# Rows of a recurrence summed behind their own chunk's solve, a value bias added after attention, and score tiles taken in pairs

**Trace summary.** The page is one execution under the profiler, slowest core; times in us unless marked ns, Lnnn a source line. Parts: engine busy times, 40 slices in busy tenths (PEclk is TensorE's granted clock), DMA queues, the critical chain, the costliest instruction groups (busy, mean ns, idle before and its releaser), DMA issues.

```text
span 614.9 us, 11602 instructions
## 1 busy us (share of the span) xinstructions
PE 418.3 (68%) x4846; PEld 252.0 (41%) x4846; DVE 419.0 (68%) x867; ACT 189.0 (31%) x351; POOL 194.4 (32%) x228
## 2 busy tenths in 40 slices
PE   5999999999996433287891790747948667313555
PEld 2666233333332122146671450634625435312552
DVE  6400877777732786642898559589898898985755
ACT  3111066666673001142775243211121111100101
POOL 4830020000000000000589726933675296153000
PEclk9655899999997585598996556565656656655667
DMA  6999910000006200000000000000000000000000
GB/s 234 256 287 173 186 41 2 2 1 3 2 1 252 91 1 0 1 1 0 2 3 1 2 1 0 3 1 1 3 1 2 3 1 1 2 0 0 2 0 9
DMA packets 9917, 24.14 MB, mean 39 GB/s; under 512 B 746, under 2 KB 5994, under 8 KB 9482
## 3 DMA queue, kind: packets, MB, share of 16 engines
q1 hardware_dynamic: 9866, 23.41, 14.1%
HBM read 16.59 MB, written 6.82 MB: 38 GB/s over the span
## 4 chain that ended last, share of the span: by engine, by line
PE 48%; DVE 39%; ACT 5%; issue 4%; POOL 4%; POOLq 0%; DVEq 0%; ACTq 0%
PE banks L687 7%; PE banks L673 6%; DVE Qf L1679 5%; PE banks L632 4%; PE banks L630 3%; PE banks L649 3%; DVE u1T L1664 3%; DVE wqk L1682 3%; PE banks L1024 3%; PE banks L1039 2%; PE banks L904 2%; PE banks L1002 2%; DVE arena L1673 2%; PE banks L1014 2%; PE banks L706 2%
## 5 line engine op out<-in xcount | busy, mean ns | idle before, releaser
L1338 DVE TENSOR_REDUCE mx<-banks 128x2 f32<-128x1024 f32 x64 | 77.2, 1222 | 53.3 <-PE banks L649 51.6
L1103 ACT ACTIVATE PT<-banks 128x512 f32<-128x512 f32 x128 | 76.5, 597 | 49.1 <-PE banks L673 44.9
L687 PE MATMUL banks<-PT,arena 128*32 128x128 f32 x1024 | 55.2, 284 | 1.2 <-ACT OT L1096 1.2
L673 PE MATMUL banks<-Qst,arena 128*128 128x256 bf16 x256 | 50.1, 277 | 3.9 <-DVE Qst L1353 3.9
L494 POOL TENSOR_TENSOR ctxT<-arena 128x256 f32<-128x256 f32 x16 | 11.6, 731 | 109.0 <-ACT arena L1163 108.3
L992 PE MATMUL banks<-cst,early 128*128 128x128 f32 x28 | 7.8, 434 | 46.1 <-DVE early L1673 46.1
L1039 PE MATMUL banks<-arena,cst 128*128 128x224 f32 (+1 forms) x64 | 16.2, 430 | 28.7 <-POOL arena L320 21.8
L1586 DVE SCALAR_TENSOR_TENSOR arena<-banks,wa1s,arena 128x254 f32<-128x254 f32 (+2 forms) x72 | 30.9, 474 | 4.4 <-ACT arena L1192 3.4
L478 POOL MEMSET arena<- 128x1280 f32 x1 | 1.2, 1170 | 102.7 <-PE banks L687 102.7
L687 PEld LDWEIGHTS banks<-PT,arena 128*32 128x32 f32 x1024 | 21.7, 108 | 27.6 <-issue 26.5
L310 POOL TENSOR_TENSOR arena<-arena 128x192 f32<-128x192 f32 x7 | 5.2, 744 | 78.6 <-DVE arena L1690 66.3
(11 more groups left out here) (376 smaller groups left out, 993.4 us busy)
## 6 DMA issues: line engine op xcount, KB each, us to landing
arena<-k_parts_dram SPq DMA_DIRECT2D x6, 768.0 KB
ctxT<-ctxT_dram SPq DMA_DIRECT2D x4, 512.0 KB, 6.2
arena<-ctx_dram SPq DMA_DIRECT2D x1, 2048.0 KB, 7.7
arena<-w_a_dram SPq DMA_DIRECT2D x1, 2048.0 KB, 12.3
k_parts_dram<-arena SPq DMA_DIRECT2D x4, 384.0 KB, 3.9
arena<-k_parts_dram SPq DMA_DIRECT2D x4, 384.0 KB
k_parts_dram<-arena SPq DMA_DIRECT2D x1, 1536.0 KB, 14.0
k_parts_dram<-arena SPq DMA_DIRECT2D x4, 256.0 KB, 3.9
```

What stands on the lines that cost most here:

```text
L673: m = pe.matmul(banks[:, 4 + n % 2, 256 * i:256 * (i + 1)], Kst[:, pair, SK * b + P * k:SK * b + P * (k + 1)], Qst[:, pair, :, b, :], star ...
L687: m = pe.matmul(banks[32 * j:32 * (j + 1), 6, 0:P], V0[:, v:v + 32], PT[:, n % 4, P * j:P * (j + 1)], start=(k == 0), stop=(k == KT - 1))
L1103: act.activation(PT[:, n % 4, :], banks[:, 4 + n % 2, :], ACT.Exp).then_inc(s["probs"], 1)
L1338: dve.tensor_reduce(mx[:, m // 8, 2 * (m % 8):2 * (m % 8) + 2], banks[:, 2 * (m % 2):2 * (m % 2) + 2, :], AX_X, ALU.max).then_inc(s["max_r ...
```

**Timings so far.**

| what | before |
|---|---|
| time, median of 3 runs (lowest to highest) | 615.28 us (614.71 to 615.48) |
| profiled execution, its own time / its span | 616.67 us / 614.9 us |
| PE busy | 418.3 us (68%) |
| DVE busy | 419.0 us (68%) |
| ACT busy, POOL busy | 189.0 us (31%), 194.4 us (32%) |
| the chain that ended last: PE, DVE, ACT, POOL, issue | 48%, 39%, 5%, 4%, 4% |
| 17 to 50 us (values): PE busy, granted clock, DMA | 33.0 of 33 us, 0.56, 256 GB/s |
| 50 to 64 us: PE busy, granted clock | 13.3 of 14 us, 0.50 |
| 150 to 180 us (attention): PE busy, granted clock | 28.3 of 30 us, 1.00 |
| 430 to 560 us (chunks): DVE, PE, POOL busy, granted clock | 115.2, 75.7, 68.6 of 130 us, 0.57 |

**Task.**

```python
# layer 0, cross attention: 16 heads of 8, 2048 keys
q, k, v = xn @ Wq.T + bq, ctx @ Wk.T + bk, ctx @ Wv.T + bv
p = softmax(q @ k.T / sqrt(8))            # for each head
x = x + (p @ v) @ Wo.T + bo
# layer 1, mixer: for each head a state S (64 x 64), token by token
#   S is decayed by a[t] (a sigmoid for each value channel), then corrected by the delta rule:
#   u[t] = beta[t] * (v[t] - k[t] @ S);  S = S + outer(k[t], u[t]);  o[t] = q[t] @ S
# 128 tokens are done as 8 chunks of 16, each chunk as 4 blocks of 4 tokens
```

**Change tried.** The value bias leaves the projection and is added by ScalarE, as a column, to the turned attention output. The attention loop takes tiles in pairs: two scores, then two weighings; the maxima are turned at tile 12 of a group instead of 15. In the mixer the turned solution is copied in whole rows of 128 and read by the products with a step of 128 elements. A chunk's output rows are weighed and summed right behind its own solve: VectorE weighs the three row groups, GpSimd the block's own ones, and GpSimd's finishing of a chunk moves from after the following chunk's sum to after that chunk's weighing.

```diff
--- before.py
+++ after.py
@@ -37,7 +37,7 @@
 C, C_N = columns(("ident", P), ("causal", P), ("head_of", H), ("cos", 8), ("sin", 8), ("first8", 8),
                  ("lanes", P), ("mean", P), ("q_scale", 1),
                  ("head_in4", 4))
-WX0, WX0_N = columns(("q", P), ("k", P), ("v", P), ("o", P), ("bq", 1), ("bk", 1), ("bv", P), ("bo", P))
+WX0, WX0_N = columns(("q", P), ("k", P), ("v", P), ("o", P), ("bq", 1), ("bk", 1), ("bv", 1), ("bo", P))
 WA0, WA0_N = columns(("qkvb", 400), ("o", P), ("bb", H), ("bo", P), ("scale", P))
 WF0, WF0_N = columns(("sig", 64), ("cw1", 32), ("cb1", 1), ("cw2", 2), ("table", 193), ("knots", 8), ("temp", 1),
                      ("oscale", 1), ("gamma", P), ("beta", P))
@@ -63,11 +63,11 @@
         XN = sb("XN", [P, B, P])
         XT = sb("XT", [P, B * P])
         ctxT = sb("ctxT", [P, B * SK])
-        early = sb("early", [P, WX0_N + WA0_N + WF0_N + WX1_N])
+        early = sb("early", [P, max(2496, WX0_N + WA0_N + WF0_N + WX1_N)])
         wx0 = early[:, 0:WX0_N]
         wa0 = early[:, WX0_N:WX0_N + WA0_N]
         wf0 = early[:, WX0_N + WA0_N:WX0_N + WA0_N + WF0_N]
-        wx1 = early[:, WX0_N + WA0_N + WF0_N:]
+        wx1 = early[:, WX0_N + WA0_N + WF0_N:WX0_N + WA0_N + WF0_N + WX1_N]
         wa1s = sb("wa1s", [P, WA1S_N])
         wf1 = sb("wf1", [P, WF1_N])
         small = sb("small", [P, 256])
@@ -231,7 +231,8 @@
         Qflat = Qst[:, :, :, :, :].rearrange("p a h b q -> p (a h b q)").bitcast(F32)
         abc = Qflat[:, 0:1024].rearrange("p (b n) -> p b n", b=B)
         S1d = Qflat[:, 1024:2048].rearrange("p (b n) -> p b n", b=B)
-        DUt = work[:, 0:1024]
+        DUo = work[:, 0:1024].rearrange("p (i l) -> p i l", i=8)
+        DUt = work[:, 0:1024].rearrange("p (i l) -> p l i", i=8)
 
         Ap = early[:, 2304:2496].bitcast(BF16).rearrange("p (i part n) -> p part n i", i=8, part=3)
         Ares = early[:, 1792:1920].rearrange("p (n i) -> p n i", i=8)
@@ -569,31 +570,34 @@
             pool.wait_ge(s["a1_gq"], 8)
             plink(own_weights(0))
             pool.wait_ge(s["a1_inv0"], 1)
+            def finish_rows(c):
+
+                pool.wait_ge(s["a1_sum"], c + 1)
+                plink(decay_rows(pool, c))
+                i = add_rows(pool, c)
+                if c >= 1:
+                    plink(i)
+                    pool.wait_ge(s["a1_skT_read"], c)
+                    i = add_state(pool, c)
+                i.then_inc(s["a1_o"], 1)
+
             for c in range(NC):
-                if c + 1 < NC:
-
-                    if c >= 1:
-                        pool.wait_ge(s["a1_rhs"], c)
-                    pool.tensor_tensor(np1.rearrange("p (b i) t -> p b i t", b=B),
-                                       preq[:, :, c + 1, 0:CH].rearrange("p (b i) t -> p b i t", b=B),
-                                       nb[:, :, None, CH * (c + 1):CH * (c + 2)].to_broadcast([P, B, 8, CH]), ALU.mult
-                                       ).then_inc(s["a1_np"], 1)
+                if c == NC - 1:
+                    finish_rows(c - 1)
                 pool.wait_ge(s["a1_u"], c + 1)
+                if c == NC - 1:
+                    weigh_rows(pool, c, 1)
+                    weigh_rows(pool, c, 2).then_inc(s["a1_pq"], 1)
+                    break
                 if c >= 1:
-
                     pool.wait_ge(s["a1_sum"], c)
-                    plink(decay_rows(pool, c - 1))
-                    i = add_rows(pool, c - 1)
-                    if c >= 2:
-                        plink(i)
-                        pool.wait_ge(s["a1_skT_read"], c - 1)
-                        i = add_state(pool, c - 1)
-                    i.then_inc(s["a1_o"], 1)
-                if c < NC - 1:
-                    weigh_own(pool, c)
-                for R in (1, 2, 3) if c < NC - 1 else (1, 2):
-                    i = weigh_rows(pool, c, R)
-                i.then_inc(s["a1_pq"], 1)
+                weigh_own(pool, c).then_inc(s["a1_pq"], 1)
+                pool.tensor_tensor(np1.rearrange("p (b i) t -> p b i t", b=B),
+                                   preq[:, :, c + 1, 0:CH].rearrange("p (b i) t -> p b i t", b=B),
+                                   nb[:, :, None, CH * (c + 1):CH * (c + 2)].to_broadcast([P, B, 8, CH]), ALU.mult
+                                   ).then_inc(s["a1_np"], 1)
+                if c >= 1:
+                    finish_rows(c - 1)
                 if c % 2 == 0 and c + 2 < NC:
 
                     invert(pool, plink, c // 2 + 1).then_inc(s["a1_inv"], 1)
@@ -627,10 +631,8 @@
                     pe.wait_ge(s["v_done"], c - 1)
                 for i in range(4):
                     k = 4 * c + i
-                    pe.matmul(banks[:, 4 + c % 2, P * i:P * (i + 1)], ctxT[:, P * k:P * (k + 1)], wx0[:, WX0["v"]],
-                              start=True, stop=False)
-                    m = pe.matmul(banks[:, 4 + c % 2, P * i:P * (i + 1)], cst[0:1, C["causal"]], wx0[0:1, WX0["bv"]],
-                                  start=False, stop=True)
+                    m = pe.matmul(banks[:, 4 + c % 2, P * i:P * (i + 1)], ctxT[:, P * k:P * (k + 1)], wx0[:, WX0["v"]],
+                                  start=True, stop=True)
                 m.then_inc(s["v_psum"], 1)
 
             def max_scores(m):
@@ -713,20 +715,22 @@
             turn_max(0)
             max_scores(9)
             keep_busy(2)
-            for n in range(N):
+            for n in range(0, N, 2):
                 g, k = divmod(n, KT)
                 score(n)
                 if n < 4:
-                    keep_busy(2, 7)
-                if n % 2 == 0 and n + AHEAD < N:
+                    keep_busy(4, 7)
+                if n + AHEAD < N:
                     max_scores((n + AHEAD) // 2)
-                if k == KT - 1 and g + 1 < NG:
+                score(n + 1)
+                if k == 12 and g + 1 < NG:
                     turn_max(g + 1)
-                if n >= 3:
-                    weigh(n - 3)
-                if k == 5 and g >= 1:
+                if n >= 2:
+                    weigh(n - 2)
+                    weigh(n - 1)
+                if k == 4 and g >= 1:
                     turn_out(g - 1)
-            for n in range(N - 3, N):
+            for n in range(N - 2, N):
                 weigh(n)
             turn_out(NG - 1)
 
@@ -950,7 +954,7 @@
                             for hp in range(2):
                                 i = pe.matmul(banks[64 * hp:64 * hp + 64, 4 + b, 64 * blk:64 * blk + 64],
                                               kN[rows, P * blk + 64 * hp:P * blk + 64 * hp + 64],
-                                              DUt[rows, 512 * hp + 64 * blk:512 * hp + 64 * blk + 64],
+                                              DUt[rows, 64 * hp + 8 * blk:64 * hp + 8 * blk + 8, :],
                                               start=(c == 1 and blk == 0), stop=(blk == 7))
                     i.then_inc(s["a1_ds"], 1)
 
@@ -1101,16 +1105,13 @@
                 if n >= 4:
                     act.wait_ge(s["pv"], n - 3)
                 act.activation(PT[:, n % 4, :], banks[:, 4 + n % 2, :], ACT.Exp).then_inc(s["probs"], 1)
-                if k == 2 and g >= 1:
+                if k == 1 and g >= 1:
                     copy_out(g - 1)
             copy_out(NG - 1)
 
-            def copy_attT(n):
-                act.wait_ge(s["attT_psum"], n + 1)
-                act.activation(attT[:, :, :].rearrange("p b t -> p (b t)"), banks[:, 7, P:3 * P], ACT.Copy
-                               ).then_inc(s["attT_ready"], 1)
-
-            copy_attT(0)
+            act.wait_ge(s["attT_psum"], 1)
+            act.activation(attT[:, :, :].rearrange("p b t -> p (b t)"), banks[:, 7, P:3 * P], ACT.Identity,
+                           bias=wx0[:, WX0["bv"]]).then_inc(s["attT_ready"], 1)
 
 
             copy_xT(1)
@@ -1258,7 +1259,7 @@
                 copy_k(c, 1)
 
                 act.wait_ge(s["a1_xdT"], c + 1)
-                act.activation(DUt[0:64, :].rearrange("p (l i) -> p i l", i=8)[:, 0:8:2, :],
+                act.activation(DUo[0:64, 0:8:2, :],
                                banks[0:64, 2, :].rearrange("p (i l) -> p i l", i=4), ACT.Copy
                                ).then_inc(s["a1_dut_act"], 1)
                 act.wait_ge(s["a1_sk"], c + 1)
@@ -1692,9 +1693,12 @@
 
             def sum_output(c):
 
-                dve.wait_ge(s["a1_pq"], c + 1)
+                if c == NC - 1:
+                    dve.wait_ge(s["a1_pq"], c + 1)
                 for R in (1, 2, 3):
                     i = sum_rows(c, R)
+                if c < NC - 1:
+                    dve.wait_ge(s["a1_pq"], c + 1)
                 return i
 
             def read_state(c):
@@ -1729,9 +1733,6 @@
                     steps.settle()
                     link(dve.tensor_tensor(got, got, cumq[:, :, c, R, 0:4], ALU.mult))
                     link(dve.tensor_tensor(own, got, y[:, :, 4 * R:4 * R + 4], ALU.add))
-                    if R == 3 and c == NC - 1:
```

(15 more changed lines are left out.)

**After the run.** New time over old: 0.8995, so faster.

The changed kernel takes 553.93 us (median of 4 runs, 551.51 to 555.77) against 615.38 us (614.71 to 617.18) measured beside it. The ratio is 0.8995, with a 95% interval of 0.8955 to 0.9035. It is 61 us faster; I had forecast 39 us.

What follows compares the result with a forecast made beforehand. TensorE was taken to bound the value projection and attention loop, VectorE the recurrence. The terms gave 615.3 - 21.5 - 6 - 13 = 574.8 us, stated as 576 us, between 566 and 588 us.

Steps and rivals of the forecast that it cites:

- 21.5 us for the values: Value projection, bound by TensorE: without the bias products some 30 of 32 tiles save about 21.5 us in all.
- 6 us for the attention loop: Attention loop, bound by TensorE: 3.9 us from the group-start wait and perhaps 2 us from fewer product changes, together 6 us.
- 13 us for the recurrence: Recurrence, bound by VectorE: 12 us over six chunks, plus 3 us at the last, less 2 us in the first.
- the stage ends near 39 us: Value projection: with the bias products gone and about 21.5 us saved, the stage ends near 39 us.
- the keys: After the value stage: keys, issued at 26 us, land before its end at about 250 GB/s, so the gain stays.
- The wait at the start of a group: Attention loop: turning the maxima at tile 12 takes away the wait at a group's start, 3.9 us.
- perhaps 2 us: Attention loop: two score tiles and two weighings in a row change the kind of product less often, perhaps 2 us.
- 4 us a chunk as freed in the solves: Recurrence: GpSimd's weighings hold up the next solve by about 4 us a chunk; moving them behind the same chunk's solve frees this.
- about 1 us as sticking out behind them: Recurrence: VectorE's row weighings, perhaps 3.5 us, less 0.5 us from the denser copy, exceed its 2.39 us wait by about 1 us.
- the danger: Recurrence: products reading the turned solution with a 512-byte step go from 1.9 to 7.6 us in seven chunks; 616 us, slower 0.02.
- The 2 us taken off for the first chunk: Recurrence, first chunk: 2 us subtracted from the recurrence's gain.
- 3 us forecast: Recurrence, last chunk: sums leaving it save 3 us.

**Why the forecast had the direction and missed the size.**

The forecast was 576 us, as 21.5 us for the values, 6 us for the attention loop and 13 us for the recurrence. Measured were 27.3, 10.3 and 24.3 us, less 0.8 us between and behind them. The gain has two main causes, and a run shows each. The one-row bias products are gone from the value stage: with them alone put back the kernel takes 574.1 us instead of 553.9 us. And in the recurrence VectorE is held up less by GpSimd and no longer waits for the mean products behind it: with the recurrence alone undone the kernel takes 579.8 us. Of the 21 us that the forecast missed, 11 are in the recurrence (9 of them at its last chunk), 6 in the values and 4 in the attention loop.

**What the bias products cost: one row between full value products.** With them alone put back the changed kernel takes 574.1 instead of 553.9 us, and what follows the values starts at 60.1 instead of 33.6 us. Their price is in two parts. Each tile took 0.83 us at the high clock; with bias products of 128 rows in the same places it takes 0.45 us. So 0.38 us a tile was paid for a product of 1 row between products of 128 rows, or 0.19 us for each of the two changes of height, 12 us over 32 tiles. On this the Trainium skill, "TensorEngine Tiling (Array Packing)", section "Key Properties", says that a change of tiling mode drains the engine; these 0.19 us would fit that, but no run here shows that a one-row product counts as another mode. The second part is the clock. With one-row products, TensorE was granted half its clock after a few us, with 100% busy time all along, and stayed there for the rest of the stage: 43.1 us for the 32 tiles before, instead of the 26.5 us that 0.83 us each make. With 128-row products in their places it was granted the full clock throughout. Why the clock fell is not shown beyond that.

**The step that failed for the values** was to take the bias product's own 0.72 us for all that goes, and the value product's 0.72 us for what stays ("the stage ends near 39 us"). Both were prices of the alternation at the low clock. Without it a value product takes 0.236 us; the stage shrinks by 35.5 us and ends at 24.7 us. Not all of that is gained. The keys land at 33.5 us, and TensorE waits 8.8 us for them, so 27.3 us remain. I had named the keys and judged rightly that they would be there by 39 us; they now set the end of the stage. The same wait is why even 32 bias products over 128 rows cost nothing (553.2 us). It has a price of its own: TensorE comes out of it at half the clock and stays there until 38.4 us, which it does not with those products in the wait.

**The attention loop: right mechanism, second term too small.** The wait at the start of a group was rightly named. What I had sized at "perhaps 2 us" was changing the kind of product less often. With the weighings put back between the scores a pair takes 1.68 us again instead of 1.55 us, 8 us over 64 pairs. I had no row that priced such a change, and put a small number for it. The same loop, started late, takes 114.7 us against 128.6 us before, 13.9 us less. In the changed kernel some 3.2 us of that are lost to a halt of 1.6 us and a dip of the clock behind it, whose cause is open.

**The six steady chunks: the cause and the total right, the terms not.** Forecast 12 us, measured 12.2 us. The forecast took 4 us a chunk as freed in the solves and about 1 us as sticking out behind them. That makes 3 us a chunk and 18 us for six; it was summed up as 2 us and 12 us. Measured were 3.2 us a chunk freed (19.3 us in all) and 1.2 us a chunk more between the solves (7.1 us). The hit on the total is partly luck.

The mechanism of the first term is the one named: GpSimd at work held up VectorE's operations at the start of a solve, and where it is idle now, one of them takes 0.43 instead of 1.61 us and a whole solve 12.0 instead of 15.5 to 16.4 us. The second term has another cause than the forecast gave. VectorE's new work does fit into its wait: the three row weighings take 2.76 us beside GpSimd (3.5 us allowed), and at the end of five of the six chunks VectorE still waits 0.2 to 0.4 us for TensorE. It is TensorE's path that grew. Its products that read the turned solution got slower (4.5 us over the six chunks, see the danger below). And in two of the chunks with a short solve, VectorE now waits 1.06 and 1.55 us for TensorE before the copy, 2.6 us in all. The 2 us taken off for the first chunk did not show at its own end (7.4 us from its solution to the next `rhs` before, 7.3 us after), but the stretch behind it got 0.9 us longer, 23.7 us after 22.9 us, where the five others gained 2.6 us each on average.

**The step that failed most: the last chunk, 3 us forecast, 12.1 us measured.** I counted the sums that left it (2.9 us from mark to mark) and looked no further; the rest was put at nothing. Two things were in the trace. First, GpSimd's work held up the start of the last solve as that of every other: the four operations that stood at 1.61, 0.75, 0.72 and 1.93 us need 0.43, 0.43, 0.22 and 0.43 us when GpSimd is idle, 3.5 us more. In the changed kernel 0.8 us of that are left and 2.7 us gained. I had multiplied this by six chunks and forgotten the seventh. Second, the mean products behind the recurrence waited for GpSimd to finish chunk 6, which now happens before the last solve is over, so they run under it and VectorE's wait of 6.6 us is gone, 6.5 us gained. With that finish alone held back, VectorE waits 6.2 us again, the stretch grows by 5.3 us and the kernel takes 557.6 us. I had followed the change only to the end of the last solve, not to the stage behind it that waits for the same signal.

**The forecast's danger was real and not small.** The forecast had named one way to a slower kernel: products that read the turned solution with a step of 512 bytes could be slowed, by 5.7 us in each of seven chunks. TensorE's rows for one such group, twice before and once after:

```profile
410.23 1.11 PE L1014 MATMUL banks<-work,arena 32*32 32x64 f32 x64
513.06 1.93 PE L1014 MATMUL banks<-work,arena 32*32 32x64 f32 x64
393.88 2.37 PE L1018 MATMUL banks<-work,arena 32*32 32x64 f32 x64
```

Read densely, the 64 products took 1.11 us where the granted clock was 0.96 and 1.93 us where it was 0.50. With the step they take 2.28 to 2.38 us, at a granted clock of 0.50 as at 1.00. Seven groups took 10.9 us before and take 16.3 us now. They lie between the copy of the solution and the next `rhs`, and this stretch grew from 6.4 to 7.2 us on average, 4.5 us over the six steady chunks. The state's products with the same operand went from 21.4 to 28.7 us. So the step cost about 0.8 us a chunk on TensorE's path, far from 5.7 us, but more than a third of the 12.2 us gained. The copy got denser and faster, 1.09 to 0.69 us, but it was hidden behind TensorE. So this part of the change probably lost time; it was not undone alone.

**What to carry to other kernels.**

Before counting the saving of a product that goes, ask what its neighbours cost without it: a run of products of one shape gives a different price from an alternation, and TensorE was 100% busy with both costs and without them. Put small additions over one row elsewhere (here, a bias added by the copy behind the attention), or give them the height of their neighbours. When work is moved to an earlier place, follow every signal that it releases to the stage that waits for it last, and count the disturbance it causes at each place where it occurs, the last one too. Check the sum from its own terms: a total that comes out can hide two terms that don't.

**What the hardware showed that I had not expected.**

- TensorE's granted clock fell to half while the engine was busy without a gap. In the kernel before it fell near 21.4 us, 4 us after one-row products had begun to alternate with full ones; with one one-row product for four tiles it fell at 24.7 us, 7.5 us after the first. With 128-row products in the same places it stayed at full.
- A bias of 32 products over 128 rows was free, 553.15 us, where 32 over one row cost 20 us.
- A halt of TensorE of 1.59 us with no releaser in the profile, in the middle of a steady loop, was followed a few us later by some 3 us at the low clock: together about 3.2 us.
- TensorE's products took the same 2.3 us for 64 at either clock once their moving operand was read with a step of 512 bytes; read densely they took 1.11 us at a granted clock of 0.96 and 1.93 us at 0.50.
